# Where rates, warming matmuls, a sine table, key folds and the last expert weights stand in an eight-core kernel

### What is the reference?

```python
x = x + scan_layer(layernorm(x))     # decay = sigmoid(x W_decay + b); h = decay * rot * h + u; y = [Re h, Im h] W_out
x = x + expert_layer(layernorm(x))
# expert_layer:
q = x @ w_q                           # batch norm of q over all 4096 tokens
sim = einsum(q, keys)                 # 8 heads, 2 halves, 32 keys each
sx, ix = top_k(sim[0], 8); sy, iy = top_k(sim[1], 8)
scores, pk = top_k(sx[..., :, None] + sy[..., None, :], 8)
h = softmax(scores) * gelu(x . down_embed[indices])
out = sum(h * up_embed[indices])
```

### What was edited?

- The rates are computed by POOL (four small operations) instead of by DVE (three).
- Seven unread pairs of matmuls stand ahead of the centring instead of ten.
- The sine table is transposed by PE ahead of the second half of the second group's spectrum instead of behind it.
- Each head's fold is made by two matmuls of 64 by 32 instead of one matmul that also covers the heads behind it, and chunk 3 is folded ahead of the similarities of chunk 1.
- In the second half of the expert layer the column weights are made block by block, each ahead of its rows.
- The joined blocks are the last two (2, 3) instead of the middle two (1, 2), their matmuls are 48 columns wide, ACT copies their low parts in halves, and the products with the gelu are made for both blocks together, in two halves of the low digit.

```diff
-        JOINED = (1, 2)
+        JOINED = (2, 3)
...
-        WARM = 10
+        WARM = 7
...
                     inputs_transposed(s)
+                    if s == 0:
+                        table_transposed(sine_p, sines, sines_done)
                     if s < LAST:
                         spectrum(s + 1, HALF if s == 0 else 1, TILES)
                     if s == 0:
-                        table_transposed(sine_p, sines, sines_done)
...
-                        m = pe.matmul(wide_p[k][:, i * NK:CHUNK * NK], wqT[:, j, :],
-                                      keysA[:, j:(k + 1) * CHUNK, :].rearrange("p j k -> p (j k)"), start=True, stop=True)
+                        for d in (slice(0, D // 2), slice(D // 2, D)):
+                            m = pe.matmul(wide_p[k][d, i * NK:(i + 1) * NK], wqT[:, j, d], keysA[:, j, :], start=True, stop=True)
...
                 folded(2)
+                folded(3)
                 first_similarities(1)
-                folded(3)
...
+                    Yt = Yw[:, 1, b * TB:(b + 1) * TB, :, :].rearrange("p t h c -> p (t h c)")
                     for t in range(b * TB, (b + 1) * TB):
-                        o = wide_w_p[b][:, (t % TB) * 4 * LO:(t % TB + 1) * 4 * LO]
-                        ins = pe.matmul(o, hot(1, t), Yw[:, 1, t, :, :].rearrange("p h c -> p (h c)"), start=True, stop=True)
-                    ins.then_inc(w_mm, 1)
+                        first = t % TB * 4 * LO
+                        n = min(WIDE_N, 512 - first % 512)
+                        ins = pe.matmul(wide_w_p[b][:, first:first + n], hot(1, t), Yt[:, first:first + n], start=True, stop=True)
+                        if t % (TB // 2) == TB // 2 - 1:
+                            ins.then_inc(w_mm, 1)
...
-                    pe.wait_ge(weighted, m * NB + b1)
                     t = slice(b0 * TB, b1 * TB)
                     for l in range(LO):
+                        if (m, b1) == (1, NB) and l % (LO // 2) == 0:
+                            pe.wait_ge(weighted, 2 * NB - 1 + l // (LO // 2))
+                        elif l == 0:
+                            pe.wait_ge(weighted, m * NB + b1)
...
-                    act.wait_ge(w_mm, NB + b + 1)
-                    act.copy(low_part[:, n % 2, :, :, :], wide_w_p[b].rearrange("p (t h r l) -> p h l r t", h=2, r=2, l=LO)[:, 1]).then_inc(low_kept, 1)
+                    low = wide_w_p[b].rearrange("p (t h r l) -> p h l r t", h=2, r=2, l=LO)[:, 1]
+                    for k in range(2):
+                        t = slice(k * TB // 2, (k + 1) * TB // 2)
+                        act.wait_ge(w_mm, NB + JOINED[0] + 2 * n + k + 1)
+                        act.copy(low_part[:, n, :, :, t], low[:, :, :, t]).then_inc(low_kept, 1)
...
+                pool.wait_ge(small_in, 16)
+                pool.tensor_scalar(rates[:, 1, :], freq, 0.1, 1.0 / (2.0 * math.pi), ALU.mult, ALU.mult).then_inc(rate_done, 1)
+                pool.wait_ge(rate_done, 1)
+                pool.tensor_scalar(rates[:, 0, :], rates[:, 1, :], COARSE, None, ALU.add).then_inc(rate_done, 1)
+                pool.wait_ge(rate_done, 2)
+                pool.tensor_scalar(rates[:, 2, :], rates[:, 0, :], COARSE, None, ALU.subtract).then_inc(rate_done, 1)
+                pool.wait_ge(rate_done, 3)
+                pool.tensor_tensor(rates[:, 3, :], rates[:, 1, :], rates[:, 2, :], ALU.subtract).then_inc(rate_done, 1)
...
-                rotation_rates()
                 first_variances(0)
                 coarse_phases()
...
+                def column_rows(m):
+
+                    hots = columns(m)
                     for t in ROW_BLOCKS[m]:
+                        column_weights(m, hots, t)
+                        dve.wait_ge(rows_done, 2 * m + 2)
                         for i in range(RS - ACT_ROWS[m]):
                             ins = dve.tensor_scalar(X[:, m, t, i, :], rowid[:, m, t, :], float(RC * i), None, ALU.is_equal)
...
+                def weighted_last():
+
+                    for n, b in enumerate(JOINED):
+                        dve.wait_ge(low_kept, 2 * (n + 1))
+                        dve.tensor_tensor(both[:, n, :, :, :], wide_w_p[b].rearrange("p (t h r l) -> p h l r t", h=2, r=2, l=LO)[:, 0],
+                                          low_part[:, n, :, :, :], ALU.add).then_inc(summed, 1)
+                    for l in (slice(0, LO // 2), slice(LO // 2, LO)):
+                        for n, b in enumerate(JOINED):
+                            t = slice(b * TB, (b + 1) * TB)
+                            dve.wait_ge(summed, n + 1)
+                            ins = dve.tensor_tensor(halves(wg)[1][:, l, :, t], both[:, n, l, :, :], halves(gelu)[1][:, l, :, t], ALU.mult)
+                        ins.then_inc(weighted, 1)
```

More of the change, by code:

```diff
@@ L224, in build @@
         number_p, wslot_p = (bank[5], bank[6]), (bank[7], bank[4])
-        w_p = bank[0:4], (bank[0], None, None, bank[1])
+        w_p = bank[0:4], (bank[0], bank[1], None, None)
         up_p = bank[7], bank[4]
-        JOINED = (1, 2)
+        JOINED = (2, 3)
         wide_w_p = dict(zip(JOINED, (mid_bank, low_bank)))
@@ L236, in build @@
         sines_done, cosines_done = sem("sines_done"), sem("cosines_done")
-        fine_done, sign_done, table_mm, table_done = sem("fine_done"), sem("sign_done"), sem("table_mm"), sem("table_done")
+        rate_done, fine_done, sign_done, table_mm, table_done = sem("rate_done"), sem("fine_done"), sem("sign_done"), sem("table_mm"), sem("table_done")
         first_ready, stats, ready, last_ready, rooted = sem("first_ready"), sem("stats"), sem("ready"), sem("last_ready"), sem("rooted")
@@ L264, in build @@
         PAIR_ENDS = 7, 14, 18, NP
-        RATE_STEPS, TABLE_STEPS = 3, 9
+        TABLE_STEPS = 6
         FIRST = 3
-        WARM = 10
+        WARM = 7
         BRIDGE = 4
@@ L848, in roots @@
                     inverse_roots(k, 0 if k < GROUPS else TILES, 2 * TILES if k >= TILES else TILES)
+                pool.wait_ge(small_in, 16)
[6 more added lines that the diff above has]
+                pool.tensor_tensor(rates[:, 3, :], rates[:, 1, :], rates[:, 2, :], ALU.subtract).then_inc(rate_done, 1)
                 pool.wait_ge(pool_consts, 1)
-                pool.wait_ge(table_step, RATE_STEPS)
                 pool.wait_ge(positions, 2)
+                pool.wait_ge(rate_done, 4)
                 pool.tensor_tensor(ph[:, 3, :, :], pos[:, :, :], rates[:, 3, :].unsqueeze(1).to_broadcast([P, TILES, F]), ALU.mult).then_inc(fine_done, 1)
@@ L975, in then @@
                     dve.wait_ge(table_step, steps[0])
[L977 to L982, removed]
                 def coarse_phases():
                     dve.wait_ge(positions, 2)
+                    dve.wait_ge(rate_done, 3)
                     then(dve.tensor_tensor(ph[:, 0, :, :], pos[:, :, :], rates[:, 2, :].unsqueeze(1).to_broadcast([P, TILES, F]), ALU.mult))
@@ L1233, in columns, with column_weights @@
                     return chain.done(ins)
-                def column_weights(m, hots):
+                def column_weights(m, hots, t):
                     chain.wait(hots)
                     dve.wait_ge(slot_split, m + 1)
-                    shape = [P, P, CS, CC]
-                    Yc = Yw[:, m, :, :, :].rearrange("p t h (i j) -> p h t i j", j=CC)
-                    dve.tensor_tensor(Yc[:, 0], Y[:, :, :, :], whi[:, m, :, :].unsqueeze(2).to_broadcast(shape), ALU.mult)
+                    shape = [P, t.stop - t.start, CS, CC]
+                    Yc = Yw[:, m, t, :, :].rearrange("p t h (i j) -> p h t i j", j=CC)
+                    dve.tensor_tensor(Yc[:, 0], Y[:, t, :, :], whi[:, m, t, :].unsqueeze(2).to_broadcast(shape), ALU.mult)
                     dve.wait_ge(low_done, m + 1)
-                    dve.tensor_tensor(Yc[:, 1], Y[:, :, :, :], wlo[:, m, :, :].unsqueeze(2).to_broadcast(shape), ALU.mult)
-                def rows(m):
-                    dve.wait_ge(rows_done, 2 * m + 2)
+                    dve.tensor_tensor(Yc[:, 1], Y[:, t, :, :], wlo[:, m, t, :].unsqueeze(2).to_broadcast(shape), ALU.mult)
+                def column_rows(m):
+                    hots = columns(m)
                     for t in ROW_BLOCKS[m]:
+                        column_weights(m, hots, t)
+                        dve.wait_ge(rows_done, 2 * m + 2)
                         for i in range(RS - ACT_ROWS[m]):
@@ L1258, in weighted_block @@
                     t = slice(b * TB, (b + 1) * TB)
[L1259 to L1267, removed]
-                    dve.tensor_tensor(halves(wg)[m][:, :, :, t], src, halves(gelu)[m][:, :, :, t], ALU.mult).then_inc(weighted, 1)
+                    src = w_p[m][b].rearrange("p (t r l) -> p l r t", r=2, l=LO)
+                    dve.tensor_tensor(halves(wg)[m][:, :, :, t], src, halves(gelu)[m][:, :, :, t], ALU.mult).then_inc(weighted, 1)
+                def weighted_last():
[9 more added lines that the diff above has]
+                        ins.then_inc(weighted, 1)
                 def expert_numbers(m):
```

(9 more changed lines are left out.)

### What does the profiler show before the change?

One profiled execution on the slowest core, in us unless ns is written; L12 is line 12 of the kernel. 1 busy time (PEld: TensorE's weight loads), 2 busy tenths in 40 slices (PEclk: granted clock), 3 DMA queues, 4 the chain that ended last, 5 costly groups with the idle time before them and its releaser, 6 DMA issues.

```text
span 133.8 us, 3255 instructions; the slowest of 8 cores (132.7 to 133.8 us)
## 1 busy us (share of the span) xinstructions
PE 107.2 (80%) x1070; PEld 89.9 (67%) x1070; DVE 113.9 (85%) x643; ACT 77.4 (58%) x176; POOL 68.1 (51%) x119
## 2 busy tenths in 40 slices
PE   5999997979999999999999996070003997879891
PEld 5988886778988989678988442050003996747890
DVE  1879899999997898973874999999999999999830
ACT  4069524586885967876165353809991114999501
POOL 4416786999899896873290875551006231200000
PEclk9999999999999999999999999965555589999999
DMA  4499899970000000000000000000000000000011
GB/s 128 134 261 294 287 339 329 321 264 7 5 2 0 0 0 7 0 0 0 0 5 0 2 0 0 2 0 0 2 0 0 7 5 0 0 0 5 5 39 39
DMA packets 3472, 8.34 MB, mean 62 GB/s; under 512 B 512, under 2 KB 1024, under 8 KB 3072
## 3 DMA queue, kind: packets, MB, share of 16 engines
q1 hardware_dynamic: 3312, 8.11, 19.2%
q10 hardware_dynamic: 144, 0.03, 0.1%
HBM read 7.88 MB, written 0.26 MB: 61 GB/s over the span
## 4 chain that ended last, share of the span: by engine, by line
PE 50%; DVE 30%; ACT 12%; POOL 3%; issue 2%; POOLq 0%; DVEq 0%; ACTq 0%
PE pair_bank L322 7%; DVE bidx L1185 6%; PE pair_bank L559 5%; PE low_bank L383 5%; PE out_bank L370 4%; PE low_bank L394 3%; DVE X L1250 3%; ACT distance L774 3%; PE out_bank L371 3%; ACT X L779 3%; PE out_bank L582 3%; DVE posu L1200 3%; PE mid_bank L559 3%; DVE best L1178 3%; DVE st L1000 3%; DVE eprod L1219 2%
## 5 line engine op out<-in xcount | busy, mean ns | idle before, releaser
L559 PE MATMUL pair_bank<-Yw,X 128*128 128x48 f16 (+2 forms) x256 | 8.7, 198 | 12.0 <-DVE X L1250 12.0
L559 PEld LDWEIGHTS pair_bank<-Yw,X 128*128 128x128 f16 x256 | 8.5, 106 | 12.4 <-DVE X L1250 12.3
L322 PE MATMUL pair_bank<-wc,xT_sb 128*128 128x256 f32 x64 | 16.4, 381 | 0.0
L834 POOL TENSOR_TENSOR rs<-ve,half_pow 128x4 f32<-128x4 f32 (+2 forms) x12 | 14.5, 1207 | 3.4 <-ACT ve L625 1.9
L636 ACT ACTIVATE scaled<-pair_bank,rs 128x256 f32<-128x256 f32 x31 | 12.6, 473 | 6.0 <-PE pair_bank L322 5.2
L1000 DVE BATCH_NORM_STATS2 st<-x_sb 128x6 f32<-128x128 f32 x60 | 13.5, 278 | 0.2
L370 PE MATMUL out_bank<-out_w_sb,gcos 128*128 128x128 f32 x60 | 12.2, 285 | 1.8 <-POOL gcos L885 1.8
L646 ACT ACTIVATE xn<-x_sb,sh,rs 128x128 f32<-128x128 f32 x30 | 12.3, 486 | 2.3 <-POOL sh L838 2.3
L885 POOL TENSOR_TENSOR gcos<-state,table 128x256 f32<-128x256 f32 x16 | 11.4, 729 | 2.5 <-DVE state L1083 1.8
L322 PEld LDWEIGHTS pair_bank<-wc,xT_sb 128*128 128x128 f32 x64 | 11.0, 190 | 1.1 <-ACT wc L667 0.2
L370 PEld LDWEIGHTS out_bank<-out_w_sb,gcos 128*128 128x128 f32 x60 | 9.1, 191 | 3.8 <-POOL gcos L885 3.6
(11 more groups left out here) (229 smaller groups left out, 288.9 us busy)
## 6 DMA issues: line engine op xcount, KB each, us to landing
x_sb<-x SPq DMA_DIRECT2D x8, 256.0 KB, 8.1
xT_sb<-xT SPq DMA_DIRECT2D x8, 256.0 KB, 9.1
key_sb<-key_w SPq DMA_DIRECT2D x1, 1296.0 KB, 14.0
wq_sb<-query_w SPq DMA_DIRECT2D x1, 1024.0 KB, 16.1
expert_sb<-expert_w SPq DMA_DIRECT2D x1, 1024.0 KB, 18.1
out_dram<-bias SPq DMA_DIRECT2D x2, 128.0 KB, 2.0
out_w_sb<-out_w SPq DMA_DIRECT2D x1, 128.0 KB, 6.1
w_in<-in_w SPq DMA_DIRECT2D x1, 96.0 KB, 2.7
```

The costliest lines, as they stand in the source:

```text
L322: m = pe.matmul(spec_p[c], xT_sb[:, g, c * P:(c + 1) * P], wc[:, :], start=True, stop=True)
L559: ins = pe.matmul(o[:, 0:w], hot(m, b * TB + t), Yt[:, first:first + w], start=(h == 0), stop=(h == 1))
L834: ins = pool.tensor_tensor(rs[:, k, c], ve[:, k, c], half_pow[:, c], ALU.pow)
```

### What were the times without the change?

| | before |
|---|---|
| time, median of 3 runs | 135.8 us (135.62 to 135.91) |
| profiled execution, its own time | 135.61 us |
| span of its slowest core (core 5) | 133.8 us |
| spans of all cores | 132.7 to 133.8 us |
| PE busy | 107.2 us (80%) |
| DVE busy | 113.9 us (85%) |
| ACT busy | 77.4 us (58%) |
| POOL busy | 68.1 us (51%) |
| chain that ended last, by engine | PE 50%, DVE 30%, ACT 12%, POOL 3% |

### What happened to the run time?

New time over old: 0.9871, so faster.

| | before | after |
|---|---|---|
| time, median | 135.73 us (6 runs) | 133.84 us (133.49 to 134.6, 6 runs) |
| ratio, 95% interval | | 0.9871 (0.9839 to 0.9902) |
| spans of the eight cores, profiled execution | 132.7 to 133.8 us, median 133.5 | 130.6 to 132.0 us, median 131.0 |

The kernel is faster by 1.3%, about 1.8 us. The median core gained 2.5 us in the profiled executions, the slowest only 1.8 us. (Over all executions the median core gained 2.0 us: 133.25 us in the table of the experiments, 131.28 us now.)

What follows compares the result with a forecast made beforehand. Chains of waits were taken as the bound, with PE the limit in the opening and at the end. Opening 1.0, sine table 0.3, fold nothing and end 0.5 us sum to 1.8 us: 134.0 us, range 133.2 to 135.1 us.

Steps and rivals of the forecast that it cites:

- the opening: First group's start, PE the limit: fewer unread pairs ahead of the centring and rates on POOL gain 1.0 us.
- the sine table: Its product waited 0.34 us for PE; transposed ahead of the spectrum's second half, it follows the scan at once: 0.3 us.
- the fold: Two narrow matmuls load as many columns as one wide; 0.98 us a chunk changes little, chunk 3 earlier counts nothing.
- the end: Last blocks joined: PE has some 0.6 us less before the contraction, whose first half covers copies, sums and products: 0.5 us.
- The three pairs: Opening on PE: three unread pairs fewer start the centring 1.4 us earlier; the slow pace gives back about 0.4 us.
- The phases and the inverse roots do not become the new limit: Opening: rates on POOL free DVE for the first statistics, keeping these from limiting; no separate size given.
- The slower case: Centring and whole spectrum at the slow pace (2 us more), final sums too late for PE: about 136.6 us; slower 0.07.

Runs made afterwards that it cites:

- The fold alone: Kernel before with only two 64 by 32 matmuls per head and chunk 3 folded ahead of chunk 1's similarities: 135.58 us, ratio 1.0004.
- the end alone: Kernel before with only column weights by block, blocks 2 and 3 joined, copies and products in halves: 135.46 us, ratio 0.9995.

### Why was the prediction right, and where it was wrong?

The time of 133.84 us lies 0.2 us beside the forecast of 134.0 us. That the sum came out is in part luck. The forecast added 1.0 us for the opening, 0.3 us for the sine table, nothing for the fold and 0.5 us for the end, 1.8 us in all. On the median core of the profiled executions they gave 0.70, 0.31, 0.57 and 0.64 us, and of the 2.5 us that this core gained only 1.8 us reached the slowest core and the time.

**The main cause of the measured outcome is the shorter opening.** Three of ten unread pairs of matmuls stood on PE ahead of the centring. With the ten put back and all else of the change kept, the kernel took 134.57 us instead of 133.84 us; on the median core the product with the sine table began 0.78 us later (15.37 instead of 14.59 us) and ACT's last copy 0.80 us later. It is the largest single part and not the whole: that kernel still gained 0.9 us on the one before. With the first group's part of the change alone (seven pairs, rates on POOL, sine table early) the kernel took 134.61 us against 135.49 us before, half of the whole gain.

- **The three pairs: mechanism right, size too large.** The step was a centring 1.4 us earlier, 0.4 us given back at the slow pace, 1.0 us kept. On the median core the centring came 1.27 us earlier, the first spectrum matmul 0.80 us (on some cores it now waited for x, 0.48 us on core 6) and ACT's scaling 0.70 us.
- **"The phases and the inverse roots do not become the new limit": wrong on half of the cores.** The inverse roots began no earlier than before (6.46 us against 6.40 us on the median core), since the four rates and the fine phases now stand ahead of them on POOL. On core 7 their input was ready at 5.50 us and POOL took it up at 6.70 us. On four of eight cores the scaling then waited for the roots and not for PE. With ten pairs put back and the rates left on POOL, the scaling began at 8.53 us against 8.45 us before: the move of the rates freed DVE where DVE was not the limit. No run has seven pairs with the rates left on DVE.
- **The sine table: right.** Its product moved by another 0.31 us over the scan before it, of 0.3 us forecast; the second half of the spectrum behind it had slack.
- **The fold: wrong, this is the step that failed.** The step was that two narrow matmuls load as many columns as one wide one, so that 0.98 us a chunk changes little and the fold is worth nothing. A chunk took 0.66 us, and the first key number came 0.57 us earlier on the median core. The unread columns are not the reason: one matmul of 128 by 32 for a head, without them, kept the pace of the wide form (2.04 us for two chunks). Nor does a half load by itself gain: 96 records of 64 columns that all write the same half of the output took 5.76 us at the full granted clock, 0.060 us each, half of the 0.12 us of a record with 128 columns. The page "TensorE: Matmul & The Clock Gate" of the Trainium skill, section "LDWEIGHTS (loading the stationary operand)", gives a load time that goes with its columns; worked out from its formula, an estimate, that is about 53 ns for 64 and 107 ns for 128. By that rule two halves cost what one whole does, as I had argued, and for loads into the same half the trace agrees (0.060 and 0.12 us). The new fold alternates between the two halves of the output, and its records take 0.035 to 0.041 us. So what helped goes with the alternation: in different halves two loads take less than one after the other, which the step had left out. (The 96 records also read one operand again and again, which the fold does not.) Of the 0.57 us, 0.28 us stand ahead of the first best keys and go with the halves (2.40 us from the first fold; 2.68 us before, and 2.67 us with whole matmuls in the new order). Whether the other 0.28 us come from the halves or from folding chunk 3 earlier no run separates.
- **The end: mechanism right, three terms off that partly cancelled.** The step was that joining both last blocks takes 0.6 us of PE time off the stretch between the last rows and the contraction, and that the first half of the contraction covers ACT's copies and DVE's work. That stretch fell from 2.74 to 1.68 us on the median core, by 1.06 us. It was read too small because the 1.22 us of a joined block held a stall: without it the block takes 0.95 us. The contraction gave 0.24 us back, since its second half now waits 0.17 us for DVE's products. And the column weights made block by block, for which the forecast had no term, let PE begin the first weights 8.7 us behind the slot numbers instead of 9.3 us. From there PE works through to the contraction without waiting for the last rows, so both parts are needed; this is read from the rows, and no run separates them. From the slot numbers to ACT's last copy 18.50 us became 17.76 us, of which some 0.2 us is the stall that is gone.
- **The slower case did not come.** The forecast named 136.6 us if the whole spectrum ran at the slow pace and the final sums came too late. The whole spectrum did not run slow: 1.89 to 1.99 us for its eight records on seven cores and 2.22 us on one, 1.97 us before. The final sums came late for PE, but by 0.17 us. Only 2 us of that case were priced, the rest of the way from 134.0 to 136.6 us was not.
- **The parts do not add up in the time.** The fold alone took 135.58 us and the end alone 135.46 us against 135.49 us before, nothing, although their median cores gained 0.5 and 0.4 us. Together with the rates and the sine table they are worth 0.9 us (134.57 us). Two places of loss are shown. With the fold alone the slowest core gained nothing (133.80 us against 133.70 us). With the end alone the slowest core gained 0.3 us, but the time held 1.98 to 2.06 us beyond that core's span in each execution, where it had held 1.75 to 1.90 us. One reason inside the cores is shown too: with the end alone PE had a gap of up to 0.62 us in six of eight cores, in the midst of equal matmuls, which vanished on all cores when 64 PE instructions were added far ahead, as many as the new fold adds. But that kernel's time stayed at 135.88 us (ratio 0.998 to 1.0032), so it is not the whole reason. What held up a few cores with the fold alone, and what the time holds beyond the spans, is open.

### What carries over to other kernels?

Read a chain of waits at the place where a change acts and ask what stands next behind the wait that it shortens, on the engine that takes on the moved work too: here it was the inverse roots on POOL. Look whether a row that a price is read from holds a stall: compare it with the same row on the other cores (1.22 us and 0.95 us here). Where small fp32 matmuls follow each other with a new load each, the load set the pace here, and two loads of 64 columns that alternate between the halves of the output were quicker than one load of 128 (0.66 us a chunk instead of 0.98 us); columns moved for nothing were free, and the granted clock of the stretch has to be read again once they are taken out. A part that shows its gain in the median core's timeline and none in the time is not yet refuted: compare all cores, subtract the slowest core's span from the time, and look for gaps without a releaser next to transfers of instructions.

### What did the runs show of the hardware that I had not expected?

PE's instructions come in transfers of 16 KB (eight on its queue in one execution), and where a border between two of them seems to fall into a dense run of small matmuls, PE stood still for up to 0.62 us; 64 instructions added 35 us earlier removed the gap on all eight cores. The Trainium skill's page "Runtime: NRT & Kernel Launch", section "Instruction fetch mechanics", says that code is refilled in blocks of 16 KB and that the cost of a border is mostly hidden. The size agrees with the trace; the cost was not hidden in a stretch where 128 matmuls with their loads take 3.38 us.

The granted clock fell in the middle of work without a pause, in the one execution of the changed kernel with whole matmuls of 128 by 32. Behind them it went on core 1 from 1.00 to 0.57 and 0.50 in the next stretches of 3 us, PE having been busy for 2.78 of the 3 us ahead of that, and it fell on all eight cores; with two halves of 64 by 32, or with the wide form, it stayed at 1.00 there on every core. The small matmuls of 64 by 32 that were put at 84 us, behind a pause of 2.2 us, took 10.42 us for 96 records on a core where the clock fell to 0.5 and 5.76 us on one where it stayed at 1.00.
